# Scales and biases in one four-row load, x's second tile on another queue, biases added behind the products

**Profile.** How to read it: one execution, slowest core, us unless ns; L and a number is a source line. 1 busy time by engine, 2 the same in 40 slices (tenths; PEclk the granted TensorE clock), 3 DMA queues, 4 the chain that set the end, 5 groups by cost and what they waited for, 6 DMA issues and landing times.

```text
span 83.7 us, 1392 instructions; the slowest of 8 cores (77.7 to 83.7 us)
## 1 busy us (share of the span) xinstructions
PE 74.4 (89%) x476; PEld 65.7 (78%) x476; DVE 67.8 (81%) x86; ACT 55.5 (66%) x124; POOL 58.3 (70%) x45
## 2 busy tenths in 40 slices
PE   3992899999996089999999999999999999999970
PEld 1350799998984089999999898989888889899560
DVE  1098999974999993199999999569699999997470
ACT  0743897977089013387877878799939797999200
POOL 6015297999999806506979797945977989989600
PEclk9999999999999956999999999999999999999999
DMA  0999989999899999999981000000000000000015
GB/s 9 224 234 306 319 180 401 309 321 320 311 355 337 335 368 338 291 286 343 361 294 52 0 0 0 0 0 0 0 8 0 0 0 0 0 0 0 8 56 195
DMA packets 5208, 13.73 MB, mean 164 GB/s; under 512 B 585, under 2 KB 850, under 8 KB 5074
## 3 DMA queue, kind: packets, MB, share of 16 engines
q1 hardware_dynamic: 5184, 13.63, 51.0%
q10 hardware_dynamic: 18, 0.01, 0.1%
HBM read 13.12 MB, written 0.52 MB: 163 GB/s over the span
## 4 chain that ended last, share of the span: by engine, by line
DVE 36%; PE 30%; ACT 13%; issue 9%; DMA 4%; POOL 2%; POOLq 2%; ACTq 0%; DVEq 0%
PE ps_g L302 9%; PE ps_y L317 7%; PE ps_u L302 7%; DVE wqkv_lo L656 7%; DVE w_raw L628 5%; ACT w_raw L423 4%; DVE w_raw L622 4%; DMA acc<-x 4%; PE ps_g L254 3%; DVE wq_sum L651 3%; DVE ps_u L640 2%; POOL dn_lo L515 2%; DVE wq_raw L701 2%; DVE att_out L706 2%; PE ps_kv L254 2%
## 5 line engine op out<-in xcount | busy, mean ns | idle before, releaser
L510 POOL TENSOR_TENSOR gu_lo<-w_raw,gu_hi 128x1024 fp32r<-128x1024 f32 x10 | 24.5, 2448 | 4.8 <-ACT gu_hi L408 4.8
L515 POOL TENSOR_TENSOR dn_lo<-w_raw,dn_hi 128x512 fp32r<-128x512 f32 x14 | 19.0, 1354 | 8.6 <-ACT dn_hi L433 8.6
L408 ACT CAST gu_hi<-w_raw 128x1024 fp32r<-128x1024 f32 x10 | 10.5, 1048 | 6.8 <-DVE w_raw L628 6.8
L423 ACT ACTIVATE w_raw<-w_raw,scale 128x128 f32<-128x128 f32 x44 | 14.1, 398 | 0.0
L628 DVE TENSOR_TENSOR w_raw<-w_raw,ps_scale 128x1024 f32<-128x1024 f32 x10 | 12.1, 1213 | 0.0
L317 PE MATMUL ps_y<-dn_lo,h_hi 128*128 128x512 f32 x26 | 10.2, 393 | 0.1
L317 PE MATMUL ps_y<-dn_hi,h_lo 128*128 128x512 f32 x26 | 10.3, 397 | 0.0
L317 PE MATMUL ps_y<-dn_hi,h_hi 128*128 128x512 f32 x26 | 10.3, 395 | 0.0
L302 PE MATMUL ps_g<-xT_hi,gu_lo 128*128 128x256 f32 x52 | 8.6, 288 | 0.3 <-POOL gu_lo L510 0.2
L433 ACT CAST dn_hi<-w_raw 128x512 fp32r<-128x512 f32 x14 | 8.7, 622 | 0.3
L646 DVE TENSOR_TENSOR h_lo<-ps_u,h_hi 128x256 fp32r<-128x256 f32 x14 | 5.9, 420 | 3.2 <-ACT h_hi L454 3.2
(11 more groups left out here) (124 smaller groups left out, 151.7 us busy)
## 6 DMA issues: line engine op xcount, KB each, us to landing
w_raw<-gu_all SPq DMA_DIRECT2D x13, 512.0 KB, 15.7
w_raw<-dn_all SPq DMA_DIRECT2D x14, 256.0 KB, 15.5
wq_raw<-wq SPq DMA_DIRECT2D x1, 1024.0 KB, 13.2
acc<-x SPq DMA_DIRECT2D x2, 256.0 KB, 3.5
wkv<-wkv_all SPq DMA_DIRECT2D x1, 512.0 KB, 10.5
w_raw<-first_gate SPq DMA_DIRECT2D x1, 256.0 KB, 5.6
w_raw<-first_up SPq DMA_DIRECT2D x1, 256.0 KB, 6.1
out<-acc SPq DMA_DIRECT2D x1, 256.0 KB, 2.0
```

The lines of the kernel that those rows point to most:

```text
L408: nc.scalar.copy(gu_hi[:, n % GU_RING], w_raw[:, n, GATE:UP + 1]).then_inc(gu_hi_done, 1)
L423: last = nc.scalar.mul(w, w, scale[:, n, s:s + 1])
L510: nc.gpsimd.tensor_tensor(gu_lo[:, n % GU_RING], w_raw[:, n, GATE:UP + 1], gu_hi[:, n % GU_RING].bitcast(F32), ALU.subtract).then_inc(gu_l ...
L515: nc.gpsimd.tensor_tensor(dn_lo[:, n % DN_RING], w_raw[:, n, DOWN], dn_hi[:, n % DN_RING].bitcast(F32), ALU.subtract).then_inc(dn_lo_done, 1)
```

**Old kernel.**

| what | value |
|---|---|
| time, median of 3 | 86.24 us |
| the profiled execution: its time | 85.56 us |
| its span, slowest core (core 6) | 83.7 us |
| spans of the seven other cores | 77.7 to 78.9 us |
| granted TensorE clock: core 6, the others | 0.980, 0.997 to 1.000 |
| TensorE (PE) busy on core 6 | 74.4 us, 89% |
| VectorE (DVE) busy on core 6 | 67.8 us, 81% |
| ScalarE (ACT) busy on core 6 | 55.5 us, 66% |
| GpSimd (POOL) busy on core 6 | 58.3 us, 70% |

**Task.**

```python
xn = layernorm(x)                                    # x [2048, 512]
q = einsum('bse,edh->bsdh', xn, Wq) + bq             # 16 x 32 per token
k = einsum('bse,edh->bsdh', xn, Wk) + bk             # 16 x 8 per token, heads repeated 4 times
v = einsum('bse,edh->bsdh', xn, Wv) + bv
a = einsum('bsde,bseh->bsdh', softmax(einsum('bsdh,bseh->bsde', q, k) / 4), v)
g, u = xn @ dequant(w1).T, xn @ dequant(w3).T        # 512 -> 1792
y = (silu(g) * u) @ dequant(w2).T                    # 1792 -> 512
return x + a + y
```

**Change tried.** Scales and biases lie in one DRAM tensor `constants` of 4 rows by 552 values, loaded by the sync engine behind x's first tile; x's second tile is loaded by ScalarE's queue. TensorE spreads scales and biases by two fp32 products with 4 rows of ones early on; ScalarE keeps a copy of the spread biases, and VectorE adds them when it moves queries, keys and values out of PSUM (a move that ScalarE did). GpSimd's clearing, rounding and splitting of the biases is gone. There are 6 and 2 warm-up products in place of 10 and 4. Gate and up of block 1 arrive by two loads. VectorE scales the down matrices of blocks 7 and 13 in place of that of block 8, and the gate and up matrices of block 11 one step earlier, and likewise those of blocks 12 and 13; ScalarE scales the down matrix of block 8.

```diff
 EPS = 1e-5
-WARM_UP, WARM_UP_MORE = 10, 4
+WARM_UP, WARM_UP_MORE = 6, 2
 GATE, UP, DOWN = 0, 1, 2
-def fused_block(nc: bass.Bass, x, scales, biases, wq, wkv_all, first_gate, first_up, gu_all, dn_all, out):
+def fused_block(nc: bass.Bass, x, constants, wq, wkv_all, gates, ups, gu_all, dn_all, out):
     T, E = x.shape
...
     LAST = NBLK - 1
-    BIAS_LO = 32
     BY_MATRIX = 4
     assert TILES == 2 and T <= BANK and DH == P and DH * REP == E == BANK and TILES * 2 * DH <= BANK
-    assert NBLK * SCALES <= BANK and NBLK == 14 and biases.shape == (REP, QKV)
+    assert NBLK * SCALES <= BANK and NBLK == 14 and constants.shape == (REP, NBLK * SCALES + QKV)
     STEADY = 4
-    SCALE_AT = {n: [n + 3] for n in range(4, EXP_STEP)} | {n: [n + 2] for n in range(EXP_STEP + 1, NBLK - 2)}
+    SCALE_AT = {n: [n + 3] for n in range(4, NBLK - 3)}
     SPLIT_AT = {n: [n + 2] for n in range(4, NBLK - 2)}
     DN_AT = {n: [n - 1] for n in range(4, NBLK - 2)} | {NBLK - 2: [NBLK - 3, NBLK - 2], LAST: [LAST]}
-    DN_SCALED_BY_DVE = [0, 1, EXP_STEP]
+    DN_SCALE_AT = {EXP_STEP - 1: [EXP_STEP - 1], NBLK - 3: [LAST]}
+    DN_SCALED_BY_DVE = [0, 1, EXP_STEP - 1, LAST]
...
             def load_gate_up(n):
-                sp.dma_start(w_raw[:, n, GATE:UP + 1], gu_all[n - 1]).then_inc(gu_in[n], 16)
+                sp.dma_start(w_raw[:, n, GATE:UP + 1], gu_all[n - 2]).then_inc(gu_in[n], 16)
-            for t in range(TILES):
-                sp.dma_start(acc[:, t], x_tiles[t]).then_inc(x_in[t], 16)
-            sp.dma_start(w_raw[:, 0, GATE], first_gate).then_inc(gu_in[0], 16)
-            sp.dma_start(w_raw[:, 0, UP], first_up).then_inc(up0_in, 16)
-            load_gate_up(1)
+            sp.dma_start(acc[:, 0], x_tiles[0]).then_inc(x_in[0], 16)
+            sp.dma_start(rows[:], constants).then_inc(constants_in, 16)
+            for n in range(2):
+                sp.dma_start(w_raw[:, n, GATE], gates[n]).then_inc(gu_in[n], 16)
+                sp.dma_start(w_raw[:, n, UP], ups[n]).then_inc(up_in[n], 16)
             load_gate_up(2)
...
             def spread_scales():
-                pe.wait_ge(scales_in, 16)
+                pe.wait_ge(constants_in, 16)
                 pe.wait_ge(ones_set, 1)
-                pe.matmul(ps_scale[:, 0:NBLK * SCALES], ones[:], scale_row[:], start=True, stop=True
+                pe.matmul(ps_scale[:, 0:NBLK * SCALES], ones[0:REP, :], rows[:, 0:NBLK * SCALES], start=True, stop=True
                           ).then_inc(scale_spread, 1)
-            def spread_biases(t):
-                pe.matmul(keys_values_queries_of(t), ones_r[:], bias_parts[:], start=True, stop=False)
+            def spread_biases():
+                pe.matmul(keys_values_queries_of(0), ones[0:REP, :], rows[:, NBLK * SCALES:], start=True, stop=True
+                          ).then_inc(bias_spread, 1)
...
                     if i == 0:
+                        if t == 0:
+                            pe.wait_ge(bias_copied, 1)
                         pe.wait_ge(wkv_hi_done, 1)
                         pe.wait_ge(wq_lo_done, 1)
-                    last = pe.matmul(to, a[:, kb, cols], w[:, kb].rearrange("p m n -> p (m n)"), start=False,
+                    last = pe.matmul(to, a[:, kb, cols], w[:, kb].rearrange("p m n -> p (m n)"), start=i == 0,
                                      stop=(i == len(parts) - 1))
...
             spread_scales()
+            spread_biases()
             warm(WARM_UP_MORE)
                 transpose_half(half)
-            pe.wait_ge(bias_lo_done, 1)
-            spread_biases(0)
             first_gate_up()
...
                     pe.wait_ge(silu_done, n + 1)
-                    spread_biases(1)
                     keys_values_queries(1)
                 if n == 4:
-                    pe.wait_ge(kv_moved, 1)
+                    pe.wait_ge(kv_moved, TILES)
             last_downs()
...
-            act.wait_ge(row_cleared, 1)
-            act.dma_start(scale_row[0:1, :], scales).then_inc(scales_in, 16)
-            act.wait_ge(bias_cleared, 1)
-            for row in (0, BIAS_LO):
-                act.dma_start(bias_raw[row:row + REP], biases).then_inc(bias_in, 16)
+            act.dma_start(acc[:, 1], x_tiles[1]).then_inc(x_in[1], 16)
             act.wait_ge(eps_set, 1)
             nc.scalar.activation(warm[:, 0:1], eps[:], ACT.Sqrt, bias=eps[:])
+            copy_scales()
             centre()
             square_roots()
-            copy_scales()
             normalize()
...
             hidden_hi(2)
+            copy_biases()
             query_weights_hi()
             gate_up_hi(5)
-            move_queries_keys_values()
             for n in range(STEADY, NBLK):
...
-            nc.gpsimd.memset(scale_row[:], 0.0).then_inc(row_cleared, 1)
-            nc.gpsimd.memset(bias_raw[:], 0.0).then_inc(bias_cleared, 1)
             nc.gpsimd.memset(eps[:], EPS).then_inc(eps_set, 1)
                                     compare_op=ALU.is_equal, fill=0.0).then_inc(ident_set, 1)
-            nc.gpsimd.tensor_copy(ones_r[:], ones[:]).then_inc(ones_r_set, 1)
-            pool.wait_ge(ones_r_set, 1)
-            pool.wait_ge(bias_in, 2 * 16)
-            nc.gpsimd.tensor_copy(bias_parts[:], bias_raw[:]).then_inc(bias_hi_done, 1)
-            pool.wait_ge(bias_hi_done, 1)
-            low = bias_parts[BIAS_LO:BIAS_LO + REP]
-            nc.gpsimd.tensor_tensor(low, bias_raw[BIAS_LO:BIAS_LO + REP], low.bitcast(F32), ALU.subtract
-                                    ).then_inc(bias_lo_done, 1)
-            pool.wait_ge(bias_lo_done, 1)
             for n, m, scaled in ((0, GATE, w_raw[:, 0, GATE]), (0, UP, w_raw[:, 0, UP]), (1, GATE, gate1[:])):
...
+            def move_queries_keys_values(t):
+                dve.wait_ge(qkv_done, t + 1)
+                of_tile = ps_g[:, 1] if t else ps_kv[:].rearrange("p t n -> p (t n)")
+                nc.vector.tensor_tensor(query[:, t], of_tile[:, 2 * DH:QKV], bias[:, 2 * DH:QKV], ALU.add
+                                        ).then_inc(query_moved, 1)
+                dve.wait_ge(query_moved, t + 1)
+                nc.vector.tensor_tensor(ps_kv[:, t], of_tile[:, 0:2 * DH], bias[:, 0:2 * DH], ALU.add).then_inc(kv_moved, 1)
             def key_products(t):
                 if t == 0:
-                    dve.wait_ge(kv_moved, 1)
+                    dve.wait_ge(kv_moved, TILES)
                 else:
...
             scale_gate_up(5)
+            move_queries_keys_values(0)
             scale_gate_up(6)
+            move_queries_keys_values(1)
             key_products(0)
...
                     piece()
-                if n == EXP_STEP:
-                    scale_down(n)
+                for b in DN_SCALE_AT.get(n, []):
+                    scale_down(b)
             hidden_lo(LAST)
...
     kv = bk.size
-    biases = np.zeros((bq.size // kv, 3 * kv), np.float32)
-    biases[0, :2 * kv] = np.concatenate([bk, bv])
-    biases[:, 2 * kv:] = bq.reshape(kv, -1).T
+    constants = np.zeros((bq.size // kv, scales.size + 3 * kv), np.float32)
+    constants[0, :scales.size + 2 * kv] = np.concatenate([scales.reshape(-1), bk, bv])
+    constants[:, scales.size + 2 * kv:] = bq.reshape(kv, -1).T
     shared = {
-        "scales": scales.reshape(1, -1), "biases": biases, "wq": k_blocks(L0_attn_Wq), "wkv_all": np.stack([k_blocks(L0_attn_Wk), k_blocks(L0_attn_Wv)], axis=2),
-        "first_gate": gate_rows[0], "first_up": up_rows[0], "gu_all": np.stack([gate_rows[1:], up_rows[1:]], axis=2),
+        "constants": constants, "wq": k_blocks(L0_attn_Wq), "wkv_all": np.stack([k_blocks(L0_attn_Wk), k_blocks(L0_attn_Wv)], axis=2),
+        "gates": gate_rows[:2], "ups": up_rows[:2], "gu_all": np.stack([gate_rows[2:], up_rows[2:]], axis=2),
         "dn_all": w2.T.reshape(inter // P, P, dim),
     shared = {name: np.ascontiguousarray(a) for name, a in shared.items()}
```

More of the change, by code:

```diff
@@ L106, in fused_block @@
         wqkv_lo = sb("wqkv_lo", [P, KB, 3, DH], F32R)
-        scale_row = sb("scale_row", [P, NBLK * SCALES])
-        bias_raw = sb("bias_raw", [P, QKV])
-        bias_parts = sb("bias_parts", [P, QKV], F32R)
+        rows = sb("rows", [REP, NBLK * SCALES + QKV])
+        bias = sb("bias", [P, QKV])
         scale = sb("scale", [P, NBLK, SCALES])
@@ L113, in fused_block @@
         ones = sb("ones", [P, P])
-        ones_r = sb("ones_r", [P, P], F32R)
         query = sb("query", [P, TILES, DH])
@@ L149, in fused_block @@
         gu_in = [sem(f"gu_in{n}") for n in range(NBLK)]
+        up_in = [sem(f"up_in{n}") for n in range(2)]
         dn_in = [sem(f"dn_in{n}") for n in range(NBLK)]
[L151 to L155, removed]
+        constants_in, wkv_in, wq_in, stored = (
+            sem(s) for s in ("constants_in", "wkv_in", "wq_in", "stored"))
+        warm_up_set, eps_set, ones_set, ident_set, ln_ops, sqrt_done, centred, xn_act_done, xn_dve_done, t_done = (
+            sem(s) for s in ("warm_up_set", "eps_set", "ones_set", "ident_set", "ln_ops", "sqrt_done", "centred",
```

(12 more changed lines are left out.)

**Predicted.** TensorE's nearly unbroken stream was taken to bound seven cores, with delayed core 6 setting the time. Gains of 0.8, 0.18 and 0.35 us less 0.2 for x gave 1.1: 86.24 - 1.1 = 85.1 us, range 79.8 to 86.1.

**After the run.** Change in run time: +2.0%.

The kernel after takes 88.05 us (median of 4 runs, 87.86 to 88.19), the kernel before 86.25 us (86.1 to 86.45). The ratio is 1.020, with a 95% interval of 1.017 to 1.023: slower by 1.8 us, where 85.1 us had been predicted.

The account below looks back on a forecast made before the run.

Parts of the forecast that it names:

- the sum's term for the clock: TensorE ahead of block 1: the 1.1 us sum held nothing for fewer warm-up products; a lower clock was only a risk.
- the strongest way to a slower time: First blocks: fewer warm-up products and a later start leave TensorE at its lower clock, with late constants; near 87.2 us.
- Late constants: Before the layer norm: constants landing late hold up ScalarE's scale copy, now ahead of the centring; part of the 87.2 us.
- x's first tile 0.2 us later: Kernel start: the two load queues may bring x's first tile some 0.2 us later, counted against the gains.
- 0.8 us from GpSimd's bias work: Layer norm: without GpSimd's bias work VectorE's variance and guess shorten, so TensorE's stream starts 0.2 + 0.6 = 0.8 us earlier.
- 0.35 us at the end: End of the stream: TensorE's wait of some 0.35 us for the low part of block 13's down matrix goes.
- 0.18 us of bias product: Head of the second accumulation: the bias product, 0.18 us of the chain of waits, goes; the first is worth nothing.
- one core's delay: Query weights on core 6: low part took 5.51 us, leaving it 5 us behind; one core in eight or more still falls behind.
- 1.1 us of savings: Whole kernel: the sum of the gains less x's later arrival, taken off 86.24 us.

Follow-up runs that it names:

- the first experiments: Three one-chip runs: ten and four warm-up products in the kernel after, 87.67 us; six and two in the kernel before, 87.78; old loads in the kernel after, 87.05.

**Why the prediction was wrong.**

The prediction was 85.1 us, faster; the kernel became slower, 88.05 us, outside the range that had been given. The step that failed is the sum's term for the clock: fewer warm-up products stood in it at nothing. The sum also took x's delay too small, and was worked out on cores that mostly do not set the time. Point by point:

- *The main cause of the measured outcome.* With fewer warm-up products TensorE runs the transposes and much of block 0 at 1.2 GHz instead of 2.4 (four transposes take 1.09 us instead of 0.63), so that block 1 starts at 14.6 us on average instead of 12.9. Everything behind is a stream of products without gaps, 70.7 to 71.3 us long on the cores at a granted clock of 0.81, and hands the delay on to the end. With six and two warm-up products in place of ten and four as the only edit, the kernel before went from 86.38 to 87.78 us: 1.40 us, beside the 1.8 us of the whole change. The prediction had named this as the strongest way to a slower time, "near 87.2 us", and gave slower 10%: a step weighed wrong, not an unseen one. In the kernel before the clock rose while the warm-up products or the scale product among them still ran: within the first ten on two cores, within the scale product on two, and only within the last four on the other four (1.19 to 1.58 us for these four instead of 1.03). That leaves little to trim.
- *Late constants.* The other half of that way, constants that hold up ScalarE's scale copy and with it the layer norm, cost nothing in the kernel after: from first statistics to transposes it takes 3.57 to 3.58 us on all eight cores.
- *The narrow products.* The change spreads scales and biases by products with four rows of ones, and the prediction gave that no weight at all. With the ten and four warm-up products, the old loads and the old place of the scale copy all put back, the kernel still took 87.98 us where the kernel before took 86.65, as one core in eight stayed at half speed to 13 us. With 128 rows in these products it took 85.70 us, and none of the eight traced cores stayed at half speed. So 2.1 us of products with four rows did not bring the clock up in time on every core, and products of 128 rows in their place did. What they cost in the change as it is, with six warm-up products, was not measured by itself.
- *Clock and page.* The Trainium skill, "TensorE: Matmul & The Clock Gate", section "What's actually happening", has TensorE clocked by how busy it has been, at half rate by default. The trace agrees: in the kernel before the first warm-up products of 512 columns follow each other at 0.43 us, the later four take 1.03 us together, about 0.26 us each, and with fewer of them the transposes run at half speed.
- *x's first tile 0.2 us later.* The direction was right, the size was not: its first statistics start 0.84 us later in the two traces (3.82 to 4.66 us, mean of the cores). Putting x's tiles back on the sync engine and the constants on ScalarE's queue gave 0.6 us of it back; with that edit alone in the kernel after it took 87.05 us, 0.67 us above the kernel before, where the whole change stood 1.80 and, on another chip, 1.15 us above it.
- *0.8 us from GpSimd's bias work.* Right on the cores where it had been read: VectorE's steps `variance` and `guess` fell from 0.47 and 0.76 us to 0.17 and 0.16 us on core 0, and first statistics to transposes from 4.58 to 3.57 us. But on cores 2, 3 and 4 both steps had taken 0.17 and 0.16 us before, with nothing to gain, so that the mean of the cores went from 4.13 to 3.58 us, by 0.55 us. The late x took more than that away. The Trainium skill, "SBUF — State Buffer", section "Who interferes with whom", says that VectorE and GpSimd share one pair of ports as an exclusive lock; the trace agrees, 0.76 us for a 128x2 operation beside GpSimd and 0.16 us without.
- *0.35 us at the end and 0.18 us of bias product.* Too small on cores at the full clock, and nothing on those at the low clock. The new schedule of weight scaling, alone in the kernel before, brought the full-clock cores from about 65.5 to 64.2 us behind block 1's start, by 1.3 us. The prediction counted one wait for a low part, at the end; core 0 of the kernel before has two more, at 56.3 and 60.9 us, where products that otherwise follow at 0.48 us for four come 0.37 and 0.29 us late; with the new schedule both delays are gone. On cores at 0.81 TensorE is slower, and with this edit they ended at 84.2 and 84.0 us where the kernel before had 84.1 and 84.0. The bias product was not tried by itself.
- *What sets the time before.* The prediction took one core's delay, a VectorE subtraction of 5.51 us on core 6 with a span of 83.7 us, for the state of affairs in the timed runs. In seven executions beside the first experiments one die was at 0.85 with spans up to 84.9 us while most cores at the full clock stood at 78.2 to 79.1. A core with such a delay (83.5 to 85.0 us) occurs as well, mostly on another chip, and costs about the same, which hid the mistake. So 1.1 us of savings was worked out on cores that mostly don't set the time; under the low clock what moves the start of the stream counts, and little else.

The sum as it should have stood, by the means of the cores: x later +0.84, layer norm -0.55, half speed up to block 1 +1.40 (4.95 to 6.35 us from transposes to block 1), together +1.69 us at block 1, behind it about -0.2 us (71.0 us on the low-clock die of the kernel before with fewer warm-up products, 70.8 after). That is +1.5 us; the time moved by 1.8, and the rest stays open.

**What to carry to other kernels.**

Judge a saving on the core that sets the time in the timed runs, at the clock it has there: compare the profile's span with the timed spans of all cores before summing anything. Warm-up products are not free time to be trimmed: whoever shortens them, or fills their place with products of a few rows, should look at the duration of the first real products on every core, not on one. Where TensorE's stream has no gaps, only its start and its clock matter, and a load that lands 0.6 us later at the very start costs as much as 0.6 us of work on the way to the first product.

**What the runs showed of the hardware.**

- The row of the granted clock shows the first low on some cores only: core 0 of the kernel after has 1.00 throughout 8 to 14 us while its four transposes take 1.09 us instead of 0.63. Cores 1 and 4, where the later warm-up products had run at full speed (0.60 and 0.61 us for two), have 0.50 there; on the other six, where they took 1.03 us, it stays at 1.00. Durations show the low on all eight.
- In the kernel after the granted clock stood at 0.81 from 18 to 20 us on to the end. The Trainium skill, "TensorE: Matmul & The Clock Gate", section "Seeing it yourself", has a peak-current limiter that takes a whole die to 13/16 of the clock under dense products on three of its cores. The trace agrees on the size, 0.81, but not on the whole die: with the old loads in the kernel after, cores 4 and 5 stood at 0.81 from 20 to 40 us and cores 6 and 7 of the same die at 1.00, and the measurement decides. How often it comes depends on the chip: on all cores on one, on one die on another, on hardly any on a third.
- At 0.81 of the clock the products of a gate or up matrix take 1.60 us of TensorE and those of a down matrix 1.58, at the full clock 1.44 and 1.39.
- VectorE's subtraction of 128x512 with both inputs in SBUF took 0.68 to 1.98 us on most cores and 5.51 us on core 6 of the kernel before, beside three GpSimd subtractions back to back; TensorE then idled over 3 us and came back at 0.50 for about 3 us. The GpSimd work alone does not decide it: core 0 has the same three, there VectorE was done in 1.96 us and the second of the three took 2.86 us instead of 2.39.
